# The convolution's last tap and bias on ScalarE instead of VectorE, in a Mamba, attention and mixture-of-experts kernel

**Profile.** One profiled execution on the slowest core, in us unless ns is written; L12 is line 12 of the kernel. 1 busy time (PEld: TensorE's weight loads), 2 busy tenths in 40 slices (PEclk: granted clock), 3 DMA queues, 4 the chain that ended last, 5 costly groups with the idle time before them and its releaser, 6 DMA issues. The chain is left out here.

```text
span 1723.2 us, 22121 instructions
## 1 busy us (share of the span) xinstructions
PE 1238.6 (72%) x7264; PEld 550.1 (32%) x7264; DVE 1338.4 (78%) x2280; ACT 1110.6 (64%) x2041; POOL 701.9 (41%) x399
## 2 busy tenths in 40 slices
PE   5124588868887688777886888588848873884994
PEld 3001432243224322432243224332323232322683
DVE  4898789888988889788979997899778972602465
ACT  4332767777776778677967686769676863682430
POOL 3464245524562356235623562346333641000265
PEclk9556788977898889878996899689968996896997
DMA  2540534145414641372228131824063404001562
GB/s 65 174 138 29 190 70 155 38 154 135 154 33 151 144 144 39 128 171 99 85 67 228 61 127 42 209 88 144 18 183 79 164 20 84 32 1 38 163 182 70
DMA packets 94023, 185.11 MB, mean 107 GB/s; under 512 B 15512, under 2 KB 48564, under 8 KB 93908
## 3 DMA queue, kind: packets, MB, share of 16 engines
q1 hardware_dynamic: 92500, 180.41, 35.2%
q0 software_dynamic: 1408, 3.29, 0.6%
HBM read 146.47 MB, written 36.86 MB: 106 GB/s over the span
## 5 line engine op out<-in xcount | busy, mean ns | idle before, releaser
L1274 DVE TENSOR_TENSOR_SCAN hst<-dA,PS 128x800 f32<-128x800 f32 x256 | 466.2, 1821 | 38.5 <-ACT dA L939 5.6
L1001 ACT ACTIVATE probs<-PS 128x400 f32<-128x400 f32 x800 | 343.0, 533 | 61.7 <-PE PS L1573 61.6
L939 ACT ACTIVATE dA<-dt_rep,a_sb 128x775 f32<-128x775 f32 x256 | 244.7, 959 | 78.6 <-DVE hst L1274 53.4
L1573 PE MATMUL PS<-q_stack,k_stack 99*128 99x400 bf16 (+1 forms) x896 | 238.5, 356 | 76.8 <-ACT probs L1001 51.0
L1269 DVE TENSOR_TENSOR PS<-u_rep,b_rep 128x800 f32<-128x800 f32 x256 | 267.6, 1045 | 14.1 <-DMA u_rep<-u_dram 2.3
L991 ACT ACTIVATE probs<-PS 128x400 f32<-128x400 f32 x400 | 200.4, 503 | 107.6 <-PE PS L1540 90.3
L1294 DVE CUSTOM_DVE_ANT_0 probs<-PS,probs 128x400 f32<-128x400 f32 x400 | 220.4, 574 | 41.6 <-issue 29.0
L796 POOL TENSOR_TENSOR sp_l<-hst,c_rep 128x800 f32<-128x800 f32 x72 | 135.6, 1883 | 196.2 <-DVE PS L1269 196.1
L1558 PE MATMUL PS<-probs,v_ext 128*32 128x400 f32 (+1 forms) x1792 | 206.9, 540 | 5.6 <-ACT probs L1001 5.6
L796 POOL TENSOR_TENSOR dt_sb<-hst,c_rep 128x800 f32<-128x800 f32 x72 | 135.7, 1884 | 110.8 <-DVE PS L1269 78.5
L1539 PE MATMUL PS<-k_stack,q_stack 96*128 96x400 bf16 (+1 forms) x448 | 152.0, 375 | 39.9 <-DVE k_neg L1253 37.5
(11 more groups left out here) (225 smaller groups left out, 2110.0 us busy)
## 6 DMA issues: line engine op xcount, KB each, us to landing
b_rep<-b_dram SPq DMA_DIRECT2D x64, 400.0 KB, 4.4
c_rep<-c_dram SPq DMA_DIRECT2D x64, 400.0 KB, 4.0
dt_rep<-dt_dram SPq DMA_DIRECT2D x64, 400.0 KB, 6.4
u_rep<-u_dram SPq DMA_DIRECT2D x64, 400.0 KB, 6.5
q_stack<-parts_dram SPq DMA_DIRECT2D x96, 100.0 KB, 4.3
k_stack<-parts_dram SPq DMA_DIRECT2D x96, 100.0 KB, 5.3
dt_dram<-dt_sb SPq DMA_DIRECT2D x16, 400.0 KB, 3.4
u_dram<-sp_l SPq DMA_DIRECT2D x16, 400.0 KB, 3.8
```

What stands on the lines that cost most here:

```text
L939: nc.scalar.activation(dA[:, i % NDA, :].rearrange("p (j t) -> p j t", t=T)[:, :, 1:T], dt_rep[:, gi, :].rearrange("p (j t) -> p j t", t=T ...
L1001: nc.scalar.activation(probs[:, j % NPROB, :], bank(4 + j % 3, HALF), ACT.Exp, scale=ATT_SCALE).then_inc(probs_ready.sem, 1)
L1274: nc.vector.tensor_tensor_scan(hst[:, i % 2, :], dA[:, i % NDA, :], dbu, 0.0, ALU.mult, ALU.add).then_inc(scan_done.sem, 1)
L1573: last = nc.tensor.matmul(bank(4 + j % 3, HALF)[strip], k_stack[:, h, kt * P:kt * P + strip.stop - strip.start], q_stack[:, h, q0:q0 + HAL ...
```

**Starting point.**

| | before |
|---|---|
| time, median of 3 runs | 1722.59 us (1722.4 to 1724.98) |
| span of the profiled execution | 1723.2 us |
| VectorE (DVE) busy | 1338.4 us (78%) |
| TensorE (PE) busy | 1238.6 us (72%) |
| ScalarE (ACT) busy | 1110.6 us (64%) |
| GpSimd (POOL) busy | 701.9 us (41%) |

**Reference program.**

```python
xz = jnp.einsum('btc,ec->bte', xr, W_in)
xc, z = jnp.split(xz, 2, axis=-1)
xp = jnp.pad(xc, ((0, 0), (D_CONV - 1, 0), (0, 0)))
xw = jnp.stack([xp[:, k:k + T, :] for k in range(D_CONV)], axis=-1)
xc = jnp.einsum('btdk,dk->btd', xw, conv_w) + conv_b
xc = jax.nn.silu(xc)
x_dbl = jnp.einsum('btd,ed->bte', xc, W_xproj)
...
y = y * jax.nn.silu(z)
```

**Patch.** ScalarE makes the tap of the current time step, with the bias (Identity with a per-channel scale and bias), from PSUM into `sp_e` for both chunks, at the head of its list for the front. VectorE waits for that and adds the three other taps as before.

```diff
+        last_tap = sig("last_tap", 2)
...
-        dve_order_f = Order(sem("dve_order_f"), 9)
+        dve_order_f = Order(sem("dve_order_f"), 7)
...
@@ ScalarE, front(n, m, f)
+                if f is not None:
+                    for ck in range(NC_):
+                        act.wait_ge(xz_up.sem, xz_up.at(f, ck + 1))
+                        if ck == 0 and m is not None:
+                            act.wait_ge(dt_ready.sem, dt_ready.at(m, NC_))
+                        nc.scalar.activation(sp_e[:, ck, :], wide((2, 6)[ck]), ACT.Identity, scale=conv_w_sb[:, ck, TAPS - 1:TAPS],
+                                             bias=conv_b_sb[:, ck:ck + 1]).then_inc(last_tap.sem, 1)
                 if n is not None:
                     act.wait_ge(oT_up.sem, oT_up.at(n, 1))
                     nc.scalar.copy(oT[:, :].rearrange("p (a t) -> p a t", a=2), halves(4)).then_inc(oT_ready.sem, 1)
@@ VectorE, convolve(ck)
-                    dve.wait_ge(xz_up.sem, xz_up.at(f, ck + 1))
+                    dve.wait_ge(last_tap.sem, last_tap.at(f, ck + 1))
                     src = wide((2, 6)[ck])
-                    fthen(nc.vector.tensor_scalar(sp_e[:, ck, :], src, conv_w_sb[:, ck, TAPS - 1:TAPS],
-                                                  conv_b_sb[:, ck:ck + 1], ALU.mult, ALU.add))
                     for back in range(1, TAPS):
```

More of the change, by code:

```diff
@@ L423, in mamba_attention_moe @@
         dve_order_e = Order(sem("dve_order_e"), 0)
-        act_order = Order(sem("act_order"), 0)
         pool_order = Order(sem("pool_order"), 0)
```

**Forecast.** The prediction took a serial chain between scan phases, VectorE's convolution, then ScalarE's SiLUs and PE's projections, as the bound. Early fronts 2.6 plus full fronts 2.4 made 5 us, shaded to 4.6 us: 1718.0 us, between 1714.5 and 1721.5 us.

**Effect.** The edit saved 0.65% of the run time.

The changed kernel takes 1710.14 us (median, 1706.17 to 1713.51) against 1722.49 us (1721.0 to 1724.98) for the kernel before, four runs of each: ratio 0.9935, 95% interval 0.9918 to 0.9953.

The account below looks back on a forecast made before the run.

Parts of the forecast that it names:

- Direction: Whole kernel: faster, 1718.0 us forecast; chances faster 0.62, within 0.2% 0.34, slower 0.04.
- most of the moved work is off the path: Sample fronts: of 17.6 us taken off VectorE, little lies on the path; ScalarE gains sixteen Identity passes.
- The term of the six full fronts: Six full fronts: of PE's 0.67 us idle before the second x projection about 0.4 us is left; 2.4 us in all.
- PE was idle only 0.67 us before the second x projection, after transposes that hang on the relu; these come 0.3 us later: Full fronts, on PE: the delayed relu makes the transposes 0.3 us later, so about 0.4 us of gain is left.
- The two early fronts, 1.3 us each: Two early fronts: first tap only changes engine, second chunk's tap is made ahead; about 1.3 us each, 2.6 us together.
- The last part of the kernel, from the last reciprocals on: Last stage: nothing changes there, nor in the scan and attention phases.

**Why the prediction was right in direction and wrong in size.**

The main cause of the gain is that ScalarE's second SiLU no longer waits for VectorE's second convolution. It starts 1.05 us sooner in each of the six full fronts (those with an attention sample) and 1.2 us sooner in each of the two early ones (those without), 6.3 + 2.5 = 8.8 us of the 12.4 us measured (ratio 0.9935, 0.9918 to 0.9953; 0.9923 in a second comparison). The rest comes with TensorE's granted clock, which was more often at its upper level in the profiles of the changed kernel; only in part is it shown why.

- **Direction, and that most of the moved work is off the path: right.** VectorE lost 16.8 us of busy time and ScalarE gained 15.6 us, and neither number is the gain. In a full front VectorE's convolution ended 1.85 us sooner (forecast 1.9 us) and only 1.05 us arrived.

- **The term of the six full fronts: wrong, 0.4 us forecast, 1.05 us measured each.** The failed step is "PE was idle only 0.67 us before the second x projection, after transposes that hang on the relu; these come 0.3 us later". The transposes did not hang on the relu. In program order PE waits for the second convolution first, since the transposes write the PSUM bank that it reads. Counted from the front's first reciprocals, before the change that convolution ended at 11.25 us and the transposes began at 11.31 us, while the relu had been done since 10.2 us and the first x projection since 11.17 us. With the convolution done at 9.4 us, the transposes followed straight behind the first x projection, at 11.24 us, and the later relu (10.4 us) cost nothing: they ended 0.1 us sooner, not 0.3 us later, which is 0.4 of the 0.65 us missed. The rest, some 0.3 us, came because the idle time had gone: the second x projection started 0.17 us before the transposes' modelled end and took 1.51 instead of 1.61 us. So ScalarE's copy of its result started 1.04 us sooner (13.66 instead of 14.70 us), and the term is worth 6 x 1.05 = 6.3 us and not 2.4 us.

- **What ends the gain in a full front.** Behind the first SiLU, which comes 0.2 us later than before, two lists have no idle time left: ScalarE's (SiLU, relu, SiLU) and PE's (first x projection, transposes, second x projection). A kernel with only the second chunk's tap moved, in the full fronts, also had full fronts of 28.43 us: one pass was enough to reach that limit. With both taps moved in the full fronts alone they took 28.38 to 28.42 us. Which of the two lists holds the last tenth of a microsecond, no run separates.

- **The two early fronts, 1.3 us each: right for the SiLU (1.22 and 1.24 us; 1.22 and 0.7 us with the taps moved in the early fronts alone), but a term was missing, which the forecast put at nothing.** In the first comparison these fronts gave 2.89 and 2.90 us. The difference, some 1.65 us each, lay in two PE projections: 1.81 and 2.87 us before against 1.58 and 1.51 us after in the first front, 2.48 and 2.35 us against 1.58 and 1.51 us in that of turn 0, with the granted clock at 0.72 and 0.66 before (means over 28 to 34 us and 169 to 174 us) and 1.00 after. PE had been idle for 2.58 and 2.28 us ahead of them; with the convolutions shorter it was 0.84 and 0.47 us. The two projections in the first front of the changed kernel:

```profile
27.74 1.58 PE L1457 MATMUL PS<-xc,w_xp_sb 128*128 128x512 f32 x4 [0.84 <-ACT xc L857]
29.16 1.51 PE L1405 MATMUL PS<-xnT,w_in_sb 128*128 128x512 f32 x4
```

- **Is it that idle time?** Where the convolution was left as before, the clock fell in 6 of 8 such fronts; where it was shortened, or an unused projection filled the idle time, in 1 of 8. In the one profile of the kernel before with that unused projection, the stretch of the first front from the second SiLU to the first Abs took 6.19 us instead of 7.84 us, with nothing else changed. So the runs point to the idle time as bearing on the clock, but it doesn't fix it: the one exception was the changed kernel's own second profile, where the projections took 3.01 and 2.71 us after only 1.37 us of idle time, and two unedited fronts of turn 0 kept the full clock after 2.29 us. The Trainium skill, in "TensorE: Matmul & The Clock Gate", section "What's actually happening", says that the number of matmuls that run at the lower clock when a kernel starts differs between runs of the same kernel. The two profiles of the changed kernel show such a difference further in, at 26 to 35 us: 6.20 against 8.78 us for the same stretch. Averaged over the traces without that projection, shorter convolutions are worth 0.8 us in each of the two fronts through the clock, an estimate from 4 and 3 traces.

- **The last part of the kernel, from the last reciprocals on: forecast unchanged, measured 3.1 and 3.6 us shorter in the two pairs of profiles.** The code there is the same. After 2.14 us of idle time in both, eight transposes, a projection and eight more transposes took 0.91, 1.61 and 1.08 us in the changed kernel and 1.59, 3.04 and 1.95 us in the kernel before: the granted clock again. Over eight profiles, of these two kernels and of four variants, it was low in all four whose early fronts were as before, and high in the four whose early fronts had the taps on ScalarE or the unused projection. Nothing in the runs shows how work 1,500 us earlier could decide that, the times of the partial kernels don't separate it from chance, and it stays open. The front of the last turn went either way with the clock: 18.81 us before and 20.44 us after in the first pair, 20.43 and 18.79 us in the second.

The two kernels that had the taps moved in the early fronts alone and in the full fronts alone gained 0.31% and 0.27%; together they make 10 us, which agrees with the 12.4 us within the intervals.

Stretches of the last part, of the kernel before and then of the changed kernel, each in its second profile:

```profile
1566.00:1576.00 10.00, 6.58 (x20) 3.97 (x20) 1.39 (x3) 1.75 (x2) 0.00 (x0) 0.52 0.00 0
```

```profile
1555.00:1565.00 10.00, 3.60 (x20) 2.23 (x20) 4.25 (x18) 1.75 (x2) 0.00 (x0) 0.86 0.00 0
```

The columns are the busy us of PE, PEld, DVE, ACT and POOL, then the granted clock, the DMA share and GB/s. Each row is 10 us from about 1.4 us after the last reciprocals: PE is busy 6.58 us at a mean granted clock of 0.52 for the same 20 matmuls that take 3.60 us at 0.86.

**What to carry to other kernels.**

When work is moved between engines, follow each consumer's waits in the program and not only the releaser that the trace names: two waits that end close together (here the relu and the second convolution, 1.05 us apart) make the later one the price, and shifting the earlier one is free. The gain ends where the list of an engine behind it has no gap left, and the least move that reaches it is enough; here one pass of two was. Before a gain of less than a per cent is laid to a stage, profile both kernels twice and compare the lengths stage by stage: the full fronts here repeated within 0.03 us in every kernel with the same edit, and what doesn't repeat should not be credited to the change.

**What the runs showed of the hardware that was not expected.**

- The Identity pass with a per-channel scale and bias took 1.02 us for 128x800 from PSUM; Abs with a bias alone took 0.93 us and a plain copy 0.81 to 0.83 us. The forecast took 0.93 us for it. It did not matter, as ScalarE was idle for 4.23 and 2.71 us before the two.
- An unused projection of 1.6 us, added to PE ahead of a wait, went with a shorter first front in the one profile taken (6.19 instead of 7.84 us from the second SiLU to the first Abs), as the two projections behind it took 1.61 and 1.52 instead of 1.78 and 2.87 us.
- The scan and attention phase of turn 3 took 149.37 us in one execution of the kernel before and 153.15 us in another, with the same work, while the fronts of 29.48 us beside them repeated within 0.03 us.
